# Scattering the experts' rows into the output array itself, with an index bound, in place of an accumulator array and its copy

## What was changed

The array `acc` goes. SyncE stores the rows of x2 directly to `out`, of the last tile only the 106 rows that `out` has. GpSimd's scatters add into `out`, and carry an index bound: a row whose number is above 6249 is dropped and is no error. The copy at the end, its semaphore and its wait go.

```diff
-    acc = nc.dram_tensor("acc", [NP + 2 * P, C], F32).ap()
...
                         sp.wait_ge(x2_ready, t + 1)
-                        sp.dma_start(acc[t * P:t * P + P, :], xm[:, t, :]).then_inc(st_x2, 16)
+                        full = min(P, N - t * P)
+                        sp.dma_start(out[t * P:t * P + full, :], xm[0:full, t, :]).then_inc(st_x2, 16)
...
                     after(sp, y_sent, total + 1)
                     sp.sem_inc(passed, 1)
-                    sp.dma_start(out.rearrange("(a b) c -> a (b c)", a=125),
-                                 acc[0:N, :].rearrange("(a b) c -> a (b c)", a=125)).then_inc(st_out, 16)
-                    sp.wait_ge(st_out, 16)
...
                         for r in range(2):
-                            pool.indirect_dma_start(acc, bass.IndirectOffsetOnAxis(ap=id_now[:, r:r + 1], axis=0),
-                                                    yo[:, r, :], None, compute_op=ALU.add).then_inc(st_y, 16)
+                            pool.indirect_dma_start(out, bass.IndirectOffsetOnAxis(ap=id_now[:, r:r + 1], axis=0),
+                                                    yo[:, r, :], None, bounds_check=N - 1, oob_is_err=False,
+                                                    compute_op=ALU.add).then_inc(st_y, 16)
                         after(pool, st_y, i * 32 + 32)
                         pool.sem_inc(y_sent, 1)
```

More of the change, by code:

```diff
@@ L1473, in gps_kernel @@
                     "tmpl_ready", "info_ready", "st_tail", "st_x2"))
-            (ld_b, ld_xr, x_mm, xt_ready, h_mm, gelu_done, y_mm, y_out, st_y, w_used, y_rows, f_dve, st_out, x_read, y_sent) = (
+            (ld_b, ld_xr, x_mm, xt_ready, h_mm, gelu_done, y_mm, y_out, st_y, w_used, y_rows, f_dve, x_read, y_sent) = (
                 sem("f_" + s, rf) for s in ("ld_b", "ld_xr", "x_mm", "xt_ready", "h_mm", "gelu_done", "y_mm", "y_out",
-                                            "st_y", "w_used", "y_rows", "dve", "st_out", "x_read", "y_sent"))
+                                            "st_y", "w_used", "y_rows", "dve", "x_read", "y_sent"))
             ld_q = [sem(f"ld_q{i}", rf) for i in range(QR)]
```

## What the kernel has to compute

```python
x = x + gnn(xn, ...) + mix(xn, ...)            # this sum is called x2 below; 6250 x 256, float32
logits = xt @ Wr + br                          # xt is the layer norm of x2
top_p, top_idx = top_k(softmax(logits), 2)     # two experts of eight for each node
y = gelu(xe @ W1[e] + b1[e]) @ W2[e] + b2[e]   # for each expert e
out = sum over the two of weight * y
x = x + out                                    # the result: x2 plus two weighted expert rows for each node
```

## Where the time went without the edit

| | |
|---|---|
| median of 3 runs | 2921.71 us (2914.71 to 2924.52) |
| the profiled execution | 2918.94 us |
| its span, first to last instruction | 2917.2 us |
| mean granted TensorE clock | 0.826 |
| PE (TensorE) busy | 2098.4 us, 72% of the span |
| DVE (VectorE) busy | 1494.7 us, 51% |
| POOL (GpSimd) busy | 1265.9 us, 43% |
| ACT (ScalarE) busy | 582.7 us, 20% |

### One profiled run, no edit

One profiled execution on the slowest core, in us unless ns is written; L12 is line 12 of the kernel. 1 busy time (PEld: TensorE's weight loads), 2 busy tenths in 40 slices (PEclk: granted clock), 3 DMA queues, 4 the chain that ended last, 5 costly groups with the idle time before them and its releaser, 6 DMA issues. The chain is left out here.

```text
span 2917.2 us, 34290 instructions
## 1 busy us (share of the span) xinstructions
PE 2098.4 (72%) x8607; PEld 1598.0 (55%) x8608; DVE 1494.7 (51%) x3105; ACT 582.7 (20%) x1504; POOL 1265.9 (43%) x1251
## 2 busy tenths in 40 slices
PE   5894777676666666666655654665399999999995
PEld 3572554454444444444433433554388888888885
DVE  7764676675667766666665656566312211221221
ACT  3551111111111111111101000333222222222221
POOL 5164555555656655566655543044322122222121
PEclk8896777877778877777887766876599999999998
DMA  8573443333333433333333332355232233222224
GB/s 261 191 262 109 117 113 109 108 111 106 111 107 110 115 99 104 109 107 110 107 92 101 100 85 63 114 187 163 96 66 59 40 63 64 37 36 64 64 37 109
DMA packets 184373, 306.88 MB, mean 105 GB/s; under 512 B 31898, under 2 KB 142852, under 8 KB 183492
## 3 DMA queue, kind: packets, MB, share of 16 engines
q0 software_dynamic: 71312, 179.36, 24.1%
q1 hardware_dynamic: 97580, 100.12, 11.2%
q10 hardware_dynamic: 15368, 26.22, 2.7%
HBM read 224.21 MB, written 87.78 MB: 107 GB/s over the span
## 5 line engine op out<-in xcount | busy, mean ns | idle before, releaser
L851 POOL DMA_INDIRECT hbuf<-table,recb x847 | 806.9, 953 | 332.3 <-issue 269.2
L938 PE MATMUL psum<-msg,ident 128*128 128x256 f32 x1840 | 606.6, 484 | 224.1 <-issue 165.7
L938 PEld LDWEIGHTS psum<-msg,ident 128*128 128x128 f32 x1840 | 445.8, 249 | 373.7 <-issue 200.8
L1125 DVE SCALAR_TENSOR_TENSOR prod<-psum,hd 128x1024 f32<-128x1024 f32 x230 | 280.6, 1220 | 517.5 <-DMA erow<-in_erow 471.2
L1577 POOL DMA_INDIRECT acc<-yo,id_now x104 | 161.5, 1553 | 639.8 <-DVE yo L1850 600.7
L1640 PE MATMUL psum<-f_xT,fw 128*128 128x256 f32 x1664 | 380.4, 387 | 32.6 <-issue 18.7
L1640 PEld LDWEIGHTS psum<-f_xT,fw 128*128 128x128 f32 x1664 | 322.4, 195 | 83.4 <-issue 21.8
L1650 PE MATMUL psum<-fw,hT 128*128 128x256 f32 x1664 | 367.8, 379 | 0.0
L1650 PEld LDWEIGHTS psum<-fw,hT 128*128 128x128 f32 x1664 | 312.1, 190 | 40.3
L1691 ACT ACTIVATE hT<-psum,fb 128x256 f32<-128x256 f32 x416 | 195.4, 474 | 600.7 <-PE psum L1640 540.3
L1128 DVE TENSOR_REDUCE al<-prod 128x32 f32<-128x1024 f32 x230 | 280.6, 1220 | 7.9
(11 more groups left out here) (324 smaller groups left out, 2361.2 us busy)
## 6 DMA issues: line engine op xcount, KB each, us to landing
xr<-xs SPq DMA_DIRECT2D x53, 260.0 KB, 2.7
hbuf<-table,recb POOLq DMA_INDIRECT x847
fw<-in_w ACTq DMA_DIRECT2D x12, 1024.0 KB, 7.2
table<-tab SPq DMA_DIRECT2D x49, 136.0 KB
hd<-hperm ACTq DMA_DIRECT2D x49, 136.0 KB
recs<-rec ACTq DMA_DIRECT2D x3, 2216.0 KB
xnd<-xn SPq DMA_DIRECT2D x49, 128.0 KB
xtd<-xT SPq DMA_DIRECT2D x49, 128.0 KB
```

Source lines behind the costliest of these rows:

```text
L851: pool.indirect_dma_start(hbuf[:, b, s, :], None, table, bass.IndirectOffsetOnAxis(ap=rec_i[:, b, s, REC // 2 - 1:REC // 2], axis=0)).then ...
L938: mm = pe.matmul(AC[:, 0:C], ident[:], msg[:, k % MR, s, :], start=(k == 0 and s == 0), stop=False, skip_group_check=True)
L1125: v.scalar_tensor_tensor(out=prod[:, k % 2, :, :], in0=Z[k % 2], scalar=0.0, in1=bc(hd[:, b, 0:C], 1, GS), op0=ALU.max, op1=ALU.mult).then ...
```

## Forecast, written ahead of the run

TensorE's matmuls bound the experts' stage, the copy alone the end. 2918.94 − 22.15 + 0 + 0 = 2896.8 us, shifted to the runs' median: 2899.5 us; own range 2891 to 2904, stated range 2890 to 2908.

## On the chip

The kernel now needs 0.57% less time.

The changed kernel takes 2903.04 us (median of 5 runs, 2899.3 to 2904.78), the kernel before 2918.99 us (5 runs, 2910.13 to 2924.52). The ratio is 0.9943 with a 95% interval of 0.9923 to 0.9964: 0.57% faster, 16.0 us by the medians. The profiled execution took 2904.2 us, its span 2902.4.

What follows compares the result with a forecast made beforehand.

Steps and rivals of the forecast that it cites:

- the copy was wholly on the path: End of kernel: the copy from acc to out starts once the last scatter lands; removing it gains 22.15 us.
- the bound, the dropped rows and the new target: GpSimd's scatters in the experts' stage: taken as 0; bound −1.2 to +1.8 us, landing in out at most 3.8 more.
- Rival B: Experts' stage: bounded scatters outgrow their 4.68 us cover and TensorE waits for xT each tile; about 3004 us, chance 0.06.
- the stores of x2 and the memory traffic: Ahead of the experts, 49 stores go to out, value 0; at the end, the copy's freed memory traffic speeds nothing else.
- Rival C: Scattered adds or edge phase lose about what the copy gave, as arrays move in memory; about 2920 us, chance 0.06.
- Nothing on record runs under the copy that would come to light: End of kernel, 2895 to 2915 us: no compute engine has work beneath the copy, so its removal uncovers nothing.
- The sign that the prediction gave for itself: End of kernel: no copy row, and the span ends some 4.2 us after the last scatter's start.
- the first of the two ways: End of kernel: work hidden beneath the copy without a row ends last instead; not priced separately.
- rival A: End of kernel: part of the copy's time comes back, 5.6 us, so about 2905 us; chance 0.10.
- the forecast: Whole kernel: median of 2899.5 us, 0.76% faster, through the copy's removal; chance 0.78.
- the second way: End of kernel: last scatters take longer in out; doubled landing 3.8 plus bound's cost 1.8 give 5.6 us back.
- The estimate from the page: Final copy: about 2.0 us plus bytes at 436 GB/s, 16.7 us; gain 5.4 us smaller, about 2905 us.

Runs made afterwards that it cites:

- the first group: Changed kernel without GpSimd's last-block drain (0.9915); kernel before with a 125-row copy (0.9932), with the index bound alone (0.9999), without that drain (1.0004).

## Review

### Why the prediction was right, and where it fell short

**Right: the copy was wholly on the path.** Take away the copy and the drain, and 22.2 us are gone from the end: the tail goes from 26.36 to 4.16 us, beside the 4.2 us that the prediction gave for it (3.8 of landing and 0.41 behind).

**Right: the bound, the dropped rows and the new target cost nothing that can be seen.** The term was taken as 0 between −1.2 and +1.8 us; the scatters keep 1552 ns and 3.8 us, and the bound alone, in its own run, has the ratio 0.9999. What came in is the move of 29 ns. No wait of TensorE for `xT` and no scatter above 4 us, which were to be signs against the prediction, shows in the trace after. Rival B, which needed 2.5 us more for each scatter, had no such row.

**Right, as far as can be seen: the stores of x2 and the memory traffic.** The last store is issued at 2055.2 us in place of 2054.8, the first scatter into the output at 2122.3 as before, and the experts' stage goes at 14.25 us for a tile. The last scatter starts at 2891.81 in place of 2890.84, and between 2888.51 and 2892.64 in the first group's four traces, so a loss of a few us ahead of it could not be told from the spread. Rival C, no change, did not come: the ratio's interval ends at 0.9964.

**Wrong: "Nothing on record runs under the copy that would come to light."** That sentence rested on the stretch from 2895 to 2915 us, where the compute engines have no busy instruction, and on the meeting of 0.2 us. Neither can show a drain: queue instructions are not counted as busy, and a meeting in which SyncE comes last is short whatever lay beneath. The term that was put at nothing and should have been there is +6.43 us; 22.15 − 6.43 = 15.7 us, and 16.0 were measured by the medians. The sign that the prediction gave for itself, an end of the span some 4.2 us after the last scatter's start, did not come: it was 10.59 us. That from 2895 to 2915 us "no engine has an instruction" was wrong too, since GpSimd's drain lies there until 2901.2.

What came true is the first of the two ways of rival A, to which the prediction gave 0.10, against 0.78 for the forecast. There the prediction itself says that the emptiness of the earlier trace rows is no proof; it did not read the queues' rows to settle that. The rival's time of about 2905 us came nearer to the 2903.04 measured than the forecast's 2899.5, but by luck: the 5.6 us were priced from the second way, longer scatters and landings, which did not come, and happen to lie near 6.43. It was luck as well that the measured time fell inside the forecast's own range of 2891 to 2904. The kernel before had a median of 2918.99 us in the five runs, 2.7 less than in the three that the forecast started from; less 22.15 that is 2896.8, which the measured time misses by 6.2 us, about the drain. The size of the gain was forecast at 0.76% and came out at 0.57%; the measured time lies inside the stated range of 2890 to 2908, which was set to hold rival A as well.

The estimate from the page "DMA: Bandwidth & Descriptors" of the Trainium skill, section "Anatomy of one DMA — SWDGE (gpsimd) path", was 16.7 us for the copy. That it lies near the measured gain is an accident: the copy itself takes 21.6 to 22.1 us in three traces, and what made the gain smaller is the drain.

### What to carry to other kernels

Before pricing the removal of the last long step of a kernel, list for every engine what it still does after its last busy instruction, queue instructions too: ask the line that opens the block. The end of the kernel is the maximum over the engines, so a step that is removed is worth its time only down to the next one beneath it. Here a row of 6.4 us lay ready to be read in the trace of before.

### What was not expected of the hardware

At the end of the last block GpSimd's drain takes 6.1 to 6.4 us even where every one of its scatters has landed and been waited for; the drains of ScalarE and VectorE in the same block take 0.36 us each. A second drain right behind takes 0.046 us, and the one of a block without DMAs of GpSimd's 0.13 us. So the cost belongs to what GpSimd has issued since its last drain; that it is the transfers, and nothing else among its instructions, these runs suggest and do not show. 104 scatters in place of 202 make it only 0.32 us shorter. In the run in which it did not have to wait for the last landing it was over 4.5 us after it, sooner than its own 6.4 us, so it does not begin with the landing. What it does in that time no run here shows. Also unexpected: an index bound that drops rows, and the output array in place of another as the target of the adding scatters, cost no measurable time.
